# Two graph convolutions: one row of 128 edges in 32 fetched by one-row transfers of SP and ScalarE

## The edit

Row 31 of each 32 rows is no longer gathered, for the first 48 rounds of 32 rows. Its 128 nodes are fetched by 128 transfers of one row each (1 KB, to one partition), whose address comes from a register: 64 are begun by SP, 8 or 16 of them after each set that it passes on, and 64 by ScalarE, all together once a round. Their nodes' numbers are first loaded as a list (`listed`) from `src_rows`. The row goes to one of 8 slots of its own behind the ring, and `feed` names that slot. SP tells TensorE of the last set of a round only when both halves have landed. In the last, 49th round row 31 holds no edges and is not fetched. `win_row` moves to partition 32 to lie beside `feed`. In the first convolution ScalarE fetches rounds up to 8 quads ahead of each of its copies for the sort.

```diff
@@ -874,13 +875,18 @@
                 for q in range(ntb // chunk):
                     at = slice(q * chunk, (q + 1) * chunk)
                     dve.wait_ge(s_rowd, q + 1)
-                    me.did(v.tensor_scalar(win_row[0:1, at], ps[0:1, 3, 0:chunk], float(NW - 1), None, ALU.min))
+                    me.did(v.tensor_scalar(win_row[:, at], ps[QUADRANT:QUADRANT + 1, 3, 0:chunk], float(NW - 1), None, ALU.min))
                     me.link(v.tensor_tensor(row_of[:, :], ps[0:1, 2, 0:chunk], step_f[0:1, at], ALU.add))
                     dve.sem_inc(s_win)
                     me.link(v.tensor_scalar(row_n[:, at], row_of[:, :], float(rows_of - 1), None, ALU.min))
                 fed = feed[:, :].rearrange("a (k f) -> a k f", f=1 + QT)
                 me.did(v.tensor_scalar(fed[:, :, 1:1 + QT], row_n[:, :].rearrange("a (k j) -> a k j", j=QT), SLOTS * QT - 1, None,
                                        ALU.bitwise_and))
+                me.did(v.tensor_scalar(turn_n, row_n[:, :], LONE.bit_length(), LONE_SLOTS - 1, ALU.arith_shift_right, ALU.bitwise_and))
+                me.settle()
+                me.link(v.scalar_tensor_tensor(turn_n.rearrange("a (k j) -> a k j", j=QT), fed[:, :, 1:1 + QT], float(LONE), turn_n.rearrange("a (k j) -> a k j", j=QT),
+                                               ALU.is_equal, ALU.mult))
+                me.did(v.tensor_tensor(fed[:, :, 1:1 + QT], fed[:, :, 1:1 + QT], turn_n.rearrange("a (k j) -> a k j", j=QT), ALU.add))
                 last_of = row_n[:, :].rearrange("a (k j) -> a k j", j=QT)[:, :, QT - 1]
                 me.link(v.tensor_scalar(fed[:, :, 0], last_of, QT.bit_length() - 1, None, ALU.arith_shift_right))
                 me.did(v.tensor_scalar(fed[:, :, 0], fed[:, :, 0], 1.0, None, ALU.add))
@@ -942,29 +948,119 @@
         body((n - 1) * SLOTS + s, n - 1, s, False, s == SLOTS - 1)
 
 
+QUADRANT = 32
+LONE = SLOTS * QT - 1
+LONE_SLOTS = 8
+LONE_ROUNDS = columns_of(E_GNN) // (SLOTS * QT)
+HALF_P = P // 2
+TOGETHER = 8
+
+
 def issue_gathers(nc, pool, table, idx, got, s_got, s_free):
 
     for g in range(sets_bound(E_GNN)):
         if g >= SLOTS:
             pool.wait_ge(s_free, g - SLOTS + 1)
-        for j in range(QT):
+        for j in range(QT if g % SLOTS < SLOTS - 1 else QT - 1):
             nc.gpsimd.indirect_dma_start(
                 out=got[:, g % SLOTS * QT + j, :], out_offset=None, in_=table,
                 in_offset=bass.IndirectOffsetOnAxis(ap=idx[:, g * QT + j:g * QT + j + 1], axis=0)).then_inc(s_got[g % SLOTS], 16)
 
 
-def pass_on(nc, sp, freed, s_got, s_rows, s_mm, s_free):
-
-    def step(g, i, s, first, last):
+def octets(eng, body):
+
+    assert LONE_ROUNDS % LONE_SLOTS == 0
+    for h in range(LONE_SLOTS):
+        body(h, h)
+    with eng.Fori(1, LONE_ROUNDS // LONE_SLOTS - 1) as o:
+        for h in range(LONE_SLOTS):
+            body(o * LONE_SLOTS + h, h)
+    for h in range(LONE_SLOTS):
+        body(LONE_ROUNDS - LONE_SLOTS + h, h)
+
+
+class LoneRows:
+
+
+
+
+
+    def __init__(self, nc, eng, engine, sem, name, listed, p0, src_rows, table, got):
+        self.nc, self.eng, self.engine, self.listed, self.p0 = nc, eng, engine, listed, p0
+        self.src_rows, self.table, self.got = src_rows, table, got
+        self.s_list, self.s_pass = sem(name + "_list"), sem(name + "_pass")
+        self.s_row = [sem(name + "_row0"), sem(name + "_row1")]
+
+    def load_list(self, r):
+        self.eng.dma_start(self.listed[0:1, self.p0:self.p0 + HALF_P],
+                           self.src_rows[bass.ds(r * (SLOTS * QT) + LONE, 1), self.p0:self.p0 + HALF_P]).then_inc(self.s_list, 16)
+
+    def await_list(self, r):
+        self.eng.wait_ge(self.s_list, r * 16 + 16)
+        self.eng.sem_inc(self.s_pass)
+
+    def fetch(self, n, h):
+
+        at = self.p0 + n * TOGETHER
+        nodes = self.nc.values_load_multi_w_load_instructions(
+            self.listed[0:1, at:at + TOGETHER], engines=[self.engine], min_val=0, max_val=NP - 1,
+            skip_runtime_bounds_check_because="a source is a node, and the list's filling is node 0")[1]
+        for p, node in enumerate(nodes):
+            self.eng.dma_start(self.got[at + p:at + p + 1, LONE + h, :], self.table[bass.ds(node, 1), :]).then_inc(
+                self.s_row[n * TOGETHER // (HALF_P // 2)], 16)
+
+    def await_rows(self, r):
+        for s_row in self.s_row:
+            self.eng.wait_ge(s_row, r * (8 * HALF_P) + 8 * HALF_P)
+
+
+def pass_on(nc, sp, freed, lone, s_got, s_rows, s_mm, s_free, s_act):
+
+    def step(r, h, s, has_lone):
+        g = r * SLOTS + s
         done = None
         if past(g, 2):
             done = sp.value_load(freed[0:1, bass.ds(g - 2, 1)], min_val=1, max_val=tiles_bound(E_GNN) // QT)
-        sp.wait_ge(s_got[s], i * (16 * QT) + 16 * QT)
+        each = 16 * (QT if s < SLOTS - 1 else QT - 1)
+        sp.wait_ge(s_got[s], r * each + each)
+        if s == SLOTS - 1 and has_lone:
+            sp.sem_inc(lone.s_pass)
+            lone.await_rows(r)
+            sp.wait_ge(s_act, r + 1)
         sp.sem_inc(s_rows)
         if done is not None:
             sp.wait_ge(s_mm, done)
             sp.sem_inc(s_free)
-    rounds(sp, sets_bound(E_GNN) // SLOTS, step)
+        if has_lone:
+            if s == 0:
+                lone.await_list(r)
+                lone.fetch(0, h)
+            if s < SLOTS - 1:
+                lone.fetch(s + 1, h)
+            if s == SLOTS - 2 and more(r, 1, LONE_ROUNDS):
+                lone.load_list(r + 1)
+    lone.load_list(0)
+
+    def one_round(r, h):
+        for s in range(SLOTS):
+            step(r, h, s, True)
+    octets(sp, one_round)
+    for s in range(SLOTS):
+        step(LONE_ROUNDS, 0, s, False)
+
+
+def lone_round(act, lone, r, h, s_free, s_act):
+
+    lone.await_list(r)
+    if past(r, LONE_SLOTS):
+        act.wait_ge(s_free, r * SLOTS - (LONE_SLOTS - 1) * SLOTS)
+        act.sem_inc(lone.s_pass)
+    for n in range(HALF_P // TOGETHER):
+        lone.fetch(n, h)
+    if more(r, 1, LONE_ROUNDS):
+        lone.load_list(r + 1)
+    lone.await_rows(r)
+    act.sem_inc(s_act)
 
 
 def row_slots(nc, feed, k):
@@ -972,8 +1068,8 @@
     at = k * (1 + QT)
     needed = nc.tensor.value_load(feed[0:1, bass.ds(at, 1)], min_val=1, max_val=sets_bound(E_GNN))
     slots = nc.values_load_multi_w_load_instructions(
-        feed[0:1, bass.ds(at + 1, QT)], engines=[mybir.EngineType.PE], min_val=0, max_val=SLOTS * QT - 1,
-        skip_runtime_bounds_check_because="the row's number is masked to a slot")[1]
+        feed[0:1, bass.ds(at + 1, QT)], engines=[mybir.EngineType.PE], min_val=0, max_val=LONE + LONE_SLOTS - 1,
+        skip_runtime_bounds_check_because="a slot is made of masked parts of the row's number")[1]
     return needed, slots
...
@@ -989,7 +1085,7 @@
...
-        got = ctx.enter_context(nc.sbuf_tensor(tag + "got", [P, SLOTS * QT, D], F32))
+        got = ctx.enter_context(nc.sbuf_tensor(tag + "got", [P, LONE + LONE_SLOTS, D], F32))
@@ -1002,15 +1098,21 @@
             counts_of = COUNTED // CT
             assert n * HALF_SLOTS == counts_of
         s_step, s_rows, s_hot, s_mm, s_add, s_free = (sem(n) for n in ("step", "rows", "hot", "mm", "add", "free"))
+        listed = ctx.enter_context(nc.sbuf_tensor(tag + "listed", [1, P], I32))
+        s_act = sem("act")
         s_got = [sem(f"got{s}") for s in range(SLOTS)]
         with nc.Block() as block:
             @block.scalar
             def _(act):
                 nc.scalar.copy(steps, c["iota_f"][:, :]).then_inc(s_step, 1)
+                lone = LoneRows(nc, act, mybir.EngineType.Activation, sem, "by_act", listed, HALF_P, src_rows, table, got)
+                lone.load_list(0)
+                octets(act, lambda r, h: lone_round(act, lone, r, h, s_free, s_act))
 
             @block.sync
             def _(sp):
-                pass_on(nc, sp, freed, s_got, s_rows, s_mm, s_free)
+                lone = LoneRows(nc, sp, mybir.EngineType.SP, sem, "by_sp", listed, 0, src_rows, table, got)
+                pass_on(nc, sp, freed, lone, s_got, s_rows, s_mm, s_free, s_act)
 
             @block.gpsimd
             def _(pool):
...
+ROWS_LEAD = 8
...
@@ -1388,11 +1495,23 @@
             @block.scalar
             def _(act):
                 nc.scalar.copy(steps, c["iota_f"][:, :]).then_inc(s_step, 1)
+                lone = LoneRows(nc, act, mybir.EngineType.Activation, sem, "by_act", listed, HALF_P, src_rows, table, got)
+                lone.load_list(0)
+                at_round = 0
+
+                def rows_before(quad):
+
+                    nonlocal at_round
+                    while at_round < LONE_ROUNDS and at_round * SLOTS + SLOTS - 1 <= quad + ROWS_LEAD:
+                        lone_round(act, lone, at_round, at_round % LONE_SLOTS, s_free, s_act)
+                        at_round += 1
+                rows_before(0)
                 act.wait_ge(s_loops, 1)
```

(3 more changed lines are left out.)

## What the kernel has to compute

```python
def gcn_conv(x, W, b, src, dst, num_nodes):
    loop = jnp.arange(num_nodes, dtype=src.dtype)
    src = jnp.concatenate([src, loop])
    dst = jnp.concatenate([dst, loop])
    deg = jax.ops.segment_sum(jnp.ones_like(dst, dtype=x.dtype), dst, num_segments=num_nodes)
    dinv = jnp.where(deg > 0, jax.lax.rsqrt(deg), 0.0)
    norm = dinv[src] * dinv[dst]
    xw = x @ W
    msg = xw[src] * norm[:, None]
    out = jax.ops.segment_sum(msg, dst, num_segments=num_nodes)
    return out + b
...
h = gcn_conv(layernorm(x), W1, b1, src, dst, N)      # 256 -> 512 features
h = gcn_conv(h, W2, b2, src, dst, N)                 # 512 -> 256 features
```

## Where the time went without the edit

| | us |
|---|---|
| time, median of 3 (lowest, highest) | 6437.08 (6425.11, 6441.11) |
| the profiled execution, its time | 6419.6 |
| its span | 6417.6 |
| GpSimd busy, over the span | 4330.1 |
| TensorE matmul busy | 4114.6 |
| VectorE busy | 3390.1 |
| ScalarE busy | 567.8 |
| first convolution, first to last gather begun | 281.7 to 2272.5 |
| second convolution, first to last gather begun | 2425.1 to 4383.9 |
| masking of the row numbers in `feed`, 1 x 1664 | 1.01 |

### Profiler output for the unedited kernel

One profiled execution on the slowest core, in us unless ns is written; L12 is line 12 of the kernel. 1 busy time (PEld: TensorE's weight loads), 2 busy tenths in 40 slices (PEclk: granted clock), 3 DMA queues, 4 the chain that ended last, 5 costly groups with the idle time before them and its releaser, 6 DMA issues. The chain is left out here.

```text
span 6417.6 us, 69082 instructions
## 1 busy us (share of the span) xinstructions
PE 4114.6 (64%) x15903; PEld 3190.1 (50%) x15904; DVE 3390.1 (53%) x6770; ACT 567.8 (9%) x1348; POOL 4330.1 (67%) x4488
## 2 busy tenths in 40 slices
PE   0355555555665585556565666667789999999700
PEld 0134444444444464444444444445778888888600
DVE  4666555566655565566566666666712222222249
ACT  2000000000000010000000000001522222222200
POOL 6577777777777716777777777772077777777660
PEclk9977778888777897787778877888599999999855
DMA  3333333333333333333333333333622222222266
GB/s 112 118 109 103 103 104 105 103 104 103 104 112 104 105 93 105 105 105 105 105 105 105 105 105 105 105 105 85 201 77 67 67 59 67 75 64 61 62 244 252
DMA packets 361483, 677.19 MB, mean 106 GB/s; under 512 B 93645, under 2 KB 230612, under 8 KB 359873
## 3 DMA queue, kind: packets, MB, share of 16 engines
q0 software_dynamic: 193216, 430.42, 24.0%
q1 hardware_dynamic: 152298, 214.48, 9.9%
q10 hardware_dynamic: 15798, 30.41, 1.2%
HBM read 543.84 MB, written 132.75 MB: 105 GB/s over the span
## 5 line engine op out<-in xcount | busy, mean ns | idle before, releaser
L951 POOL DMA_INDIRECT v_got<-rows,gnn_idx x1568 | 1482.4, 945 | 629.0 <-issue 477.3
L951 POOL DMA_INDIRECT u_got<-rows,gnn_idx x1568 | 1514.3, 966 | 477.5 <-issue 477.5
L1366 PE MATMUL ps<-u_got,u_hot 128*128 x3328 | 1147.3, 506 | 834.0 <-issue 326.9
L1084 PE MATMUL ps<-v_got,v_hot 128*128 x3328 | 1135.8, 502 | 728.4 <-SPq L963 398.1
L1366 PEld LDWEIGHTS ps<-u_got,u_hot 128*128 128x128 f32 x3328 | 800.1, 252 | 1175.8 <-issue 1036.7
L1877 POOL DMA_INDIRECT a_got<-rows,ffn_idx x1122 | 1080.4, 963 | 341.9 <-issue 341.9
L1084 PEld LDWEIGHTS ps<-v_got,v_hot 128*128 128x128 f32 x3328 | 791.7, 249 | 998.1 <-issue 861.7
L1176 DVE TENSOR_TENSOR Z<-Z,ps 128x256 f32 x1664 | 698.5, 420 | 813.9 <-PE ps L1366 630.8
L1054 DVE TENSOR_TENSOR Z<-Z,ps 128x256 f32 x1664 | 698.8, 420 | 742.9 <-PE ps L1084 559.2
L1980 PE MATMUL ps<-a_xt,a_w 128*128 128x256 f32 x3136 | 703.4, 380 | 8.4 <-DMA a_b2r<-in_L_ffn_b 8.4
L1991 PE MATMUL ps<-a_w,a_hid 128*128 128x256 f32 x3136 | 700.8, 379 | 0.0
(11 more groups left out here) (396 smaller groups left out, 2463.0 us busy)
## 6 DMA issues: line engine op xcount, KB each, us to landing
made<-a_y SPq DMA_DIRECT2D x49, 1024.0 KB, 4.6
g_y<-made SPq DMA_DIRECT2D x49, 1024.0 KB, 8.4
u_got<-rows,gnn_idx POOLq DMA_INDIRECT x1568, 2.7
v_got<-rows,gnn_idx POOLq DMA_INDIRECT x1568, 2.7
a_got<-rows,ffn_idx POOLq DMA_INDIRECT x1122
places<-a_rows ACTq DMA_DIRECT2D x11, 1224.0 KB, 5.7
rows<-Z SPq DMA_DIRECT2D x7, 1792.0 KB, 12.2
rows<-Z SPq DMA_DIRECT2D x49, 256.0 KB, 2.2
```

The lines of the kernel that those rows point to most:

```text
L951: nc.gpsimd.indirect_dma_start(out=got[:, g % SLOTS * QT + j, :], out_offset=None, in_=table, in_offset=bass.IndirectOffsetOnAxis(ap=idx[: ...
L1084: m = nc.tensor.matmul(part[:, s % 2, j, :], hot[:, s % 4, j, :], got[:, bass.ds(slots[j], 1), :], start=True, stop=True)
L1366: m = nc.tensor.matmul(part[:, k % 2, j, :], hot[:, k % 4, j, :], got[:, bass.ds(slots[j], 1), :], start=True, stop=True)
```

## A guess before measuring

GpSimd's gathers were taken to bound both convolutions: 6437 - 122 for fewer gathers + 4 for the layout = 6319 us, plus 15 for starts and late rows, about 6334. Likeliest 6335 us, 8 in 10 between 6310 and 6700 us.

## Measured

New time over old: 1.0300, so slower.

The changed kernel takes 6626.93 us (median of 4, 6621.15 to 6639.0) where the kernel before took 6437.27 us: a ratio of 1.0300, with a 95% interval of 1.0279 to 1.0321. It is 190 us slower.

What follows compares the result with a forecast made beforehand.

Steps and rivals of the forecast that it cites:

- GpSimd bounded both convolutions: Both convolutions: GpSimd's 1,568 gathers each start 1.25 us apart, 0.945 to 0.966 us of work plus 0.30 us of issue.
- 98 gathers fewer are worth 122 us, less 4 for the layout: 49 gathers fewer per convolution save 1.25 us each, 122 us together; three small VectorE operations in the layout add 4 us.
- SP and ScalarE keep up: Convolutions: each engine begins 64 transfers within a 38.75 us round if one takes at most 0.605 us, address work included.
- rows passed on late: Convolutions: SP passes rows on late while beginning transfers; this and the starts' first fetches and list loading add 15 us.
- the end of each convolution stays the same: End of both convolutions: time there was forecast to be about the same as before.
- The way to the other side: Convolutions: 0.65 us transfers make rounds 44.6 us, GpSimd waits, 440 us added, about 6880 us; slower by over 0.3%: 0.36.

## Afterwards

### Why the prediction was wrong

**The main cause.** The kernel became 190 us slower because SP's queue became the slowest part of each round of 32 rows. SP begins 64 one-row transfers, loads their node numbers, passes on eight sets and frees eight, one after the other. In the second convolution a round with transfers took it 42.7 us, 40.6 of its own work and 2.1 of waiting, against 38.75 us for GpSimd's 31 gathers and 40.0 us for the 32 of before. Three runs show it. With SP's transfers halved in number and doubled in size, at equal bytes (every second row is then the wrong one), the kernel took 6308.88 us, against 6426.9 us for the kernel before beside it; the same on ScalarE changed nothing (6622.66 us); and one more register load of about 0.6 us on SP, eight times a round, cost 438 us (one run).

**That GpSimd bounded both convolutions: right.** Before, it stood idle in them for issue alone, its gathers 1.25 us apart.

**That 98 gathers fewer are worth 122 us, less 4 for the layout: right.** With SP relieved as above the kernel took 118 us less than the kernel before. The three operations added to the layout took 1.0, 1.9 and 1.9 us.

**That SP and ScalarE keep up if 64 transfers fit in 38.75 us, 0.605 us each: the step that failed.** It compared the transfers with the whole round, as though SP had nothing else to do. A transfer itself was put at 0.41 us plus up to 0.19 us for its register work, and passed that test: it measured 0.42 us on SP with its register work, and with its share of the number load 0.42 + 0.61 / 8 = 0.50 us, 32 us a round. That 0.41 and 0.42 agree is luck: the 0.41 was the low end of the spacing of SP's large loads in the last stage, 0.40 and 0.51 us from start to start, and here the instruction of the transfer is 0.225 us of the 0.42. But SP already had 6.2 us of work a round, each set's load from `freed` and its semaphores, and that stood in the trace of the kernel before: its queue waited 1648.1 of 1953 us, so it worked the other 305. With it a transfer could have cost (38.75 - 6.2) / 64 = 0.51 us, so that there was next to no room. Two things came on top that no row of before showed: passing on grew from 6.2 to 7.8 us a round, as each load from `freed` took 0.50 us in place of 0.31 (why is open), and the lists and the loop took 0.9 us. Together SP's own work was 40.6 us, 1.9 us too much before anything waits. ScalarE, which has nothing else to do in the second convolution, needed 36.5 us a round there and did not limit it.

**That rows passed on late cost a few microseconds, part of the 15 us for starts: wrong in size.** SP waits for TensorE before it frees a set, and the eight transfers of the step stand behind that wait. While SP had slack, this wait was 2.2 us in a convolution; in the changed kernel it was 119.8 us. Beginning the transfers ahead of that wait brought the kernel to 6440.58 us. That is 14 us above the kernel before beside it, in place of 190: some 176 us back. The 132 us by which this is still above the 6308.88 us of the relieved kernel are mostly SP's own work: its round still took 40.6 us, now with almost no waiting. The wait is not a cause by itself: with the order kept and half the transfers it was 14.1 us. So SP's own work ate what the gathers had saved, and its waits, harmful once the queue was full, made the rest of the loss.

**That the end of each convolution stays the same: wrong by a little.** The stretches behind the last gathers of the two convolutions grew by 9 and 17 us, as SP was behind with its sets.

**The way to the other side, a transfer of 0.65 us that makes GpSimd wait for free slots: right in what happens, wrong in why.** GpSimd did wait for SP's frees, 198.0 us in the second convolution, but a transfer costs 0.42 us, and the round is full through what stands beside the transfers.

**The numbers.** 6335 us was forecast, a gain of 102 us, and 6626.93 us measured, a loss of 190 us. That is within the range of 6310 to 6700 us; a slower kernel had been given a chance of 0.36.

The Trainium skill, page DMA: Bandwidth & Descriptors, section "Issuing engines are not separate DMA queues", says that beginning DMAs on several engines saves only the sequencer's time for beginning them, and that this is usually small beside the transfer. The first half agrees with this case, where GpSimd's time for a gather, 1.25 us, was the whole gain sought. The second did not hold up as a guide for small transfers in a row: beginning 64 of 1 KB took 26.9 of SP's 42.7 us a round, and the measurement decides. How long the movement of one of them took no run shows. The Trainium skill, page Perfetto Trace Analysis, section "DMA Instruction — HWDGE (DVE, Sync)", says that the profiled time of such an instruction leaves out the movement of the data. The trace of the kernel before agrees: SP's loads of 1,024 KB in the last stage show as 0.36 us and more, and landed 8.4 us after issue in the median.

### What to carry to other kernels

Before work goes to a "free" engine, subtract what its queue already does in a period, register loads and semaphores included; the queue's waiting time in the trace of before is the most there is to spend, 1648 of 1953 us here. Leave a margin: the work that SP already had grew by 1.6 us a round beside the new. A queue that both hands over buffers and begins transfers holds up the slowest engine as soon as it is full, and then even harmless waits in it cost time, so put transfers ahead of waits. A transfer of two neighbouring rows took hardly more of SP's instruction time than one of one row, 0.237 against 0.225 us: make few larger ones where the data lie so. Moving transfers from SP to a queue that hands nothing over would be another way; no run here tried it.

### What the runs showed of the hardware

- A one-row transfer of 1 KB with its address from a register took SP's queue 0.41 us from start to start in the median, only 0.225 us of it in the instruction of the transfer; ScalarE's took 0.228 us and about 0.39 us from start to start.
- Loading eight numbers from SBUF into registers took SP 0.529 us and ScalarE 0.827 us in the median, more than beginning a transfer. The Trainium skill, page DMA: Bandwidth & Descriptors, section "Latency and other measured facts", gives about 600 ns as the least for such a load; SP's were shorter, down to 0.524 us for eight numbers and 0.262 us for one, and the measurement decides.
- SP's load of one number from `freed` took 0.268 us in the median in the kernel before, and 0.454 us once SP also loaded lists and began transfers, 0.453 us even where its queue had slack again. The cause is open.
- 128 more plain transfers a round beside the gathers left the gathers at 945 ns each, at a DMA share of 0.34; with SP's 64 made into 32 of twice the size it was still 945 ns, at a share of 0.38, and the rows landed in time.
